# Four-layer kernel on one core: two groups of the middle layer one tile earlier, and two additions issued later in their tile

## The edit

In the hosting passes the last two groups of layer 2 start in tiles 19 and 22 and not in 20 and 23, and the last three output steps lie in tiles 22, 25 and 26 and not in 23, 26 and 27. On VectorE the two additions that follow the four scaling products are no longer issued right behind these, but after all the other pieces of the tile. In tile 28 that is behind the low half of the split product and the low parts of the next pass's positions. In tile 2 the scaling is the last piece already, so there the order stays.

```diff
-L2_START = [6, 8, 10, 12, 14, 17, 20, 23]
+L2_START = [6, 8, 10, 12, 14, 17, 19, 22]
 QT_STEP = [22, 28, 30]
-OUT_STEP = [9, 11, 13, 15, 17, 20, 23, 26, 27]
+OUT_STEP = [9, 11, 13, 15, 17, 20, 22, 25, 26]
...
                         tt(t, t, psum[:, pair + q, :], ALU.mult).then_inc(S["scaled_ready"], 1)
+
+            def add_half(y, i):
+                h = 2 * y + i
                 for q in range(2):
                     dve.wait_ge(S["scaled_ready"], 4 * h + 2 * q + 2)
                     xv = xtv(batch(y))[:, 1, (2 * i + q) * CHUNK:(2 * i + q + 1) * CHUNK]
...
                 for item in turns_last(n):
                     turn(item)
+                for kind, k, i in turns_first(n) + turns_last(n):
+                    if kind == "z":
+                        add_half(k, i)
                 if t in (0, 2) and y < NL and hosted(y) is not None:
                     sum_rows(y - 1, t // 2)
```

## The computation

```python
def layer1_and_3(x, gamma):
    q = xs.reshape(B, C*R*R, hw)
    energy = einsum('bci,bcj->bij', q, q)
    d = sqrt(diagonal(energy))
    attn = softmax(energy / (d[:, :, None] * d[:, None, :]))
    out = gamma * einsum('bcj,bij->bci', q, attn) + xs
def layer2(pair):
    gate = sigmoid(pair @ W_gate + b_gate)
    left = pair @ W_left + b_left + (pair @ W_eq + b_eq)
    out = left * sum(pair @ W_right + b_right, axis=2) * gate
    out = out @ W_out + b_out
    return layer_norm(out + pair, ln_scale, ln_bias)
```

## Where the time went without the edit

| | |
|---|---|
| median of 3 runs | 2571.63 us (2569.55 to 2580.17) |
| the profiled execution | 2580.86 us, span 2579.1 us |
| TensorE (PE) busy | 2500.2 us, 97% |
| PE weight loads (PEld) busy | 1797.3 us, 70% |
| VectorE (DVE) busy | 1469.6 us, 57% |
| ScalarE (ACT) busy | 1238.9 us, 48% |
| GpSimd (POOL) busy | 475.6 us, 18% |

### One profiled run, no edit

The page is one execution under the profiler, slowest core; times in us unless marked ns, Lnnn a source line. Parts: engine busy times, 40 slices in busy tenths (PEclk is TensorE's granted clock), DMA queues, the critical chain, the costliest instruction groups (busy, mean ns, idle before and its releaser), DMA issues. The chain is left out here.

```text
span 2579.1 us, 34525 instructions
## 1 busy us (share of the span) xinstructions
PE 2500.2 (97%) x12772; PEld 1797.3 (70%) x12776; DVE 1469.6 (57%) x2291; ACT 1238.9 (48%) x2166; POOL 475.6 (18%) x463
## 2 busy tenths in 40 slices
PE   8999999999999999987999999999999999999998
PEld 6765556655566556643688878878888888787886
DVE  3355534556255643556546678676464567867744
ACT  3233443344333443335456465565564646646554
POOL 3110101010111001000001254252020214415401
PEclk9999999999999999988899999999999999999999
DMA  3000000000000000110140310403406022031151
GB/s 98 21 25 14 25 13 25 25 25 13 25 25 25 9 17 17 51 40 5 29 66 1 58 25 7 65 13 82 66 28 112 10 40 43 1 55 28 41 75 33
DMA packets 428934, 88.76 MB, mean 34 GB/s; under 512 B 343008, under 2 KB 428768, under 8 KB 428768
## 3 DMA queue, kind: packets, MB, share of 16 engines
q1 hardware_dynamic: 428768, 86.55, 17.3%
HBM read 27.78 MB, written 16.78 MB: 17 GB/s over the span
## 5 line engine op out<-in xcount | busy, mean ns | idle before, releaser
L1534 DVE TENSOR_TENSOR pg<-pexp,pg 128x1024 fp32r<-128x1024 f32 x256 | 339.1, 1324 | 374.5 <-ACT pg L1076 373.0
L1244 DVE TENSOR_REDUCE mpart<-psum 128x2 f32<-128x1024 f32 (+1 forms) x288 | 335.8, 1166 | 371.3 <-PE psum L658 294.7
L1021 ACT ACTIVATE prob<-psum 128x1024 f32<-128x1024 f32 (+1 forms) x288 | 282.2, 982 | 442.2 <-PE psum L690 308.7
L551 PE MATMUL psum<-pg,t_planes 128*128 128x512 f32 x1024 | 416.7, 407 | 3.5 <-DVE pg L1534 3.4
L1076 ACT ACTIVATE pg<-pexp 128x1024 fp32r<-128x1024 f32 x256 | 271.5, 1060 | 296.0 <-PE psum L553 294.9
L553 PE MATMUL psum<-pg,t_planes 128*128 128x512 f32 x1024 | 405.1, 396 | 0.0
L552 PE MATMUL psum<-pg,t_planes 128*128 128x512 f32 x1024 | 404.7, 395 | 0.0
L551 PE MATMUL psum<-planes,w2h 128*128 128x512 f32 x576 | 261.5, 454 | 0.0
L551 PE MATMUL psum<-xn_planes 128*128 128x512 f32 (+3 forms) x640 | 236.3, 369 | 0.6
L552 PE MATMUL psum<-xn_planes 128*128 128x512 f32 (+3 forms) x640 | 232.8, 364 | 0.0
L553 PE MATMUL psum<-xn_planes 128*128 128x512 f32 (+3 forms) x640 | 232.2, 363 | 0.0
(11 more groups left out here) (231 smaller groups left out, 4206.7 us busy)
## 6 DMA issues: line engine op xcount, KB each, us to landing
kept<-kept SPq DMA_DIRECT2D x496, 64.0 KB, 2.3
kept<-stash SPq DMA_DIRECT2D x144, 64.0 KB, 2.3
xin<-in_x SPq DMA_DIRECT2D x32, 256.0 KB, 3.2
obuf<-in_x SPq DMA_DIRECT2D x32, 256.0 KB, 2.8
after_layer<-obuf SPq DMA_DIRECT2D x32, 256.0 KB, 2.4
xt_a<-after_layer SPq DMA_DIRECT2D x4, 1024.0 KB, 7.4
xt_b<-after_layer SPq DMA_DIRECT2D x4, 1024.0 KB, 9.2
out_x<-xt_a SPq DMA_DIRECT2D x16, 256.0 KB, 2.6
```

Source lines behind the costliest of these rows:

```text
L551: mm(o, wh, xh, start=start, stop=False)
L1021: a(prob[:, e % 4, :, w0:], psum[:, exp_bank(g, i):exp_bank(g, i) + 2, w0:], ACT.Exp).then_inc(S["exp_done"], 1)
L1244: red(mpart[:, 2 * tp:2 * tp + 2, kc], psum[:, bank:bank + 2, 0:width], AX.X, ALU.max).then_inc(S["s_drained"], 1)
L1534: tt(Pl[:, n % 2], pexp[:, n % 2], Ph[:, n % 2].bitcast(F32), ALU.subtract).then_inc(S["pl_ready"], 1)
```

## On the chip

Run time went down by 0.54%.

| | before | after |
|---|---|---|
| median | 2574.41 us of 6 runs (2569.55 to 2580.17) | 2559.74 us of 6 runs (2558.43 to 2569.03) |
| profiled execution, span | 2579.1 us | 2567.3 us |
| PE busy | 2500.2 us | 2498.7 us |
| DVE busy | 1469.6 us | 1447.9 us |
| POOL busy | 475.6 us | 465.5 us |

The ratio is 0.9946, with a 95% interval of 0.9931 to 0.9961: faster by 0.54%, some 14 us (14.7 us between the medians), where about 8 us were forecast.

What follows compares the result with a forecast made beforehand. TensorE, busy 97% of the span, was taken as the bound, so only short waits could be won: 6.4 + 2.8 = 9.2 us, less about 1.5, near 8 us, giving 2563.8 us, range 2559 to 2571.

Steps and rivals of the forecast that it cites:

- The sum: Hosting passes: 9.2 us of vanishing tile 28 waits less about 1.5 us of new waits, near 8 us gained.
- 0.7 us wait for the scaled stash: Tile 28, four hosting passes: moving the last output step to tile 26 removes this TensorE wait, 2.8 us in all.
- 1.6 us wait for the positions' low parts: Tile 28, after the positions' transposes: putting the additions behind takes 2.85 us off the path and removes 6.4 us.
- 1 to 2 us of new waits: Tile 22, where output step, transposed group and positions meet: VectorE gets over a tile's work at once; total over four passes.
- third small wait: Behind low parts at the output step in another tile: 1.0 us that goes or changes place.
- The rival: Tile 22: one piece of slack per bank pair, TensorE waits 3 us or more each pass, some 2575 us; no separate chance.

## Review

### Why the prediction was right in direction and short in size

**What the cause was.** The last two groups' earlier tiles made the whole gain. With them alone, and the additions where they had been, the kernel ran at 0.9949 of before (interval 0.9931 to 0.9966) against 0.9946 for both halves of the change. From the transposes of the scaling factors in tile 28 to those of the inverse norms in tile 0 of the next pass TensorE took 10.40 us in both, against 13.13 before. The additions' place alone was worth somewhat over a quarter of it, 3.7 us in the trace and 0.9985 in time, and nothing on top of the other half.

**The sum gave each half a wait of its own: wrong.** It said that the moved layer norm removes the 0.7 us wait for the scaled stash, and the moved additions the 1.6 us wait for the positions' low parts. But both waits hang on one chain on VectorE. With the last layer norm out of tile 27 the scaling starts 0.7 us after TensorE begins the transposes of the factors and not 3.0 us after (1555.94 - 1555.20 and 1557.39 - 1554.43), 2.2 us earlier. Without any wait TensorE wants the low parts 9.03 us after the start of those transposes. They were ready 11.66 us after it in the kernel before (1564.81 + 1.28 - 1554.43), and 8.90 us after it with the groups' tiles moved alone. Of these 2.76 us, 2.22 come from the earlier scaling. The rest comes from the split's low half, which stands in the same chain and took 1.21 us in place of 2.33 (before, GpSimd was still adding when it began; now GpSimd is done at 1552.73 and it begins at 1553.20), less 0.59 us that the additions took longer. By this working, which is an estimate, the earlier scaling by itself would have left a wait of 0.4 us.

Both halves remove the wait for the low parts, so they do not add; the total was not hurt by this, since the sum counted that wait once. What was luck is that GpSimd did not stand in the way, of which the sum said nothing. With the additions moved alone its inverse norms kept TensorE waiting 0.7 us in each hosting pass. In the changed kernel GpSimd's half of the layer norm has left too, and they are ready 1.2 us before TensorE wants them (1565.60 - 1564.36).

**The size of the two waits: 9.2 us by the rows of waits, 10.9 us by the starts of the matmuls.** An idle time in the timeline is counted from the modelled end of the matmul before. Without a wait the next matmul starts before that end. Timeline of PE in tile 28, before and then after:

```profile
1558.10 1.11 PE L773 MATMUL psum<-ident,xt_a 128*128 128x128 f32 x8
1559.92 0.66 PE L861 MATMUL psum<-ident,kept 128*128 128x128 f32 x4 [0.71 <-DVE stash L1289]
...
1564.15 0.40 PE L553 MATMUL psum<-pg,t_planes 128*128 128x512 f32 x1
1566.14 0.66 PE L861 MATMUL psum<-ident,kept 128*128 128x128 f32 x4 [1.59 <-DVE t_planes L1250]
```

```profile
1558.88 1.11 PE L773 MATMUL psum<-ident,xt_a 128*128 128x128 f32 x8
1559.83 0.60 PE L861 MATMUL psum<-ident,kept 128*128 128x128 f32 x4
...
1564.00 0.39 PE L553 MATMUL psum<-pg,t_planes 128*128 128x512 f32 x1
1564.23 0.60 PE L861 MATMUL psum<-ident,kept 128*128 128x128 f32 x4
```

Before, the energies after the first wait started 1.82 us after the transposes ahead of them, after the change 0.95 us: 0.87 us lost where the row says 0.71. The second wait says 1.59 and cost 1.99 - 0.23 = 1.76. The rest, 0.1 us a pass, is slower first matmuls after a wait (0.66 us for four transposes against 0.60).

**A row of 3.4 us was overlooked.** TensorE also waited 0.85 us for the split's low half in tile 25 of each hosting pass. That wait had nothing to do with tile 28. The subtraction that makes this low half ran beside GpSimd's half of a layer norm and took twice its time. VectorE before, and after in the same tile, with GpSimd idle:

```profile
1720.71 2.31 DVE L1534 TENSOR_TENSOR pg<-pexp,pg 128x1024 fp32r<-128x1024 f32 x1 [2.46 <-ACT pg L1076]
```

```profile
1719.08 1.22 DVE L1537 TENSOR_TENSOR pg<-pexp,pg 128x1024 fp32r<-128x1024 f32 x1 [3.22 <-ACT pg L1076]
```

GpSimd before, in that stretch:

```profile
1719.53 1.04 POOL L1669 TENSOR_TENSOR xt_b<-xt_b,rstd 128x512 f32<-128x512 f32 x1
1720.64 1.29 POOL L1671 TENSOR_TENSOR xt_b<-xt_b,ln_b 128x512 f32<-128x512 f32 x1
1721.89 2.28 POOL L1658 TENSOR_TENSOR gl<-ug,gh 128x512 fp32r<-128x512 f32 x1
```

The change moved that layer norm away. That this is what freed the subtraction is read from the two traces; no run tried it by itself. By the starts of the matmuls the wait cost 1.0 us a pass (1723.16 - 1721.92, less the usual 0.23).

**The new waits were put in the wrong tile and too low.** The forecast was 1 to 2 us of new waits where four pieces meet in tile 22. There was none in tile 22, and the third small wait that the sum left open (1.0 us in all) went. The new wait is 0.83 us in tile 20, four times, 1.0 us each by the starts of the matmuls (1692.21 - 1690.98, less the usual 0.23). Group 6 is now transposed in tile 19 and multiplied in tile 20, and the energies of both tiles are taken from stored mirror images, without TensorE. So TensorE is ready for the products 3.2 us after the start of the transposes (1687.98), but VectorE has the low part only 4.1 us after it (1691.37 + 0.69):

```profile
1692.21 0.47 PE L551 MATMUL psum<-th,sqh 128*128 128x512 f32 x1 [0.83 <-DVE tl L1393]
```

With group 6 put back to tile 20 and only group 7 earlier this wait was gone, though 0.6 us for a copy on GpSimd came in its place and the kernel took 2560.05 us, level with the change. So the terms inside a pass, by the starts of the matmuls, were about 0.4 us (the row's 0.25) and 1.0 us out and 1.0 us in. Measured from tile 4 to tile 28 the net is 0.5 us a pass (131.73 - 131.21), 2.1 us in four; the last 0.1 us is not told apart.

**The sum with its measured terms.** Instead of 9.2 less 1.5: 10.9 us at tile 28 and 2.1 us inside the passes, 13.0 us of the 14.7 us between the medians; the interval of the ratio, 10 to 18 us, covers both. The rival, 12 us of new waits in tile 22, did not come. The measured median, 2559.74 us, lay 0.7 us inside the lower end of the range, and the gain of 0.54% just over the bound of 0.5% that had been given 0.12 (0.83 went to a gain below it; the interval takes in both sides).

**What stays open.** A layer norm has a half on VectorE and a half on GpSimd, and both left the way to tile 28. That VectorE's half gave 2.2 of the 2.76 us is read from the starts; that the faster low half is owed to GpSimd's half is read from the timelines, and no run moved one half without the other. With only VectorE's additions moved, GpSimd's chain became the next limit (0.7 us a pass), and with GpSimd's additions held back behind VectorE's the kernel became 13 us slower, most of it through late inverse norms. So both engines were within a microsecond or two of holding TensorE up.

### What to carry to other kernels

- Two waits that hang on one chain are not two gains. Ask of each part of a change how early it makes the last link, and compare that with all deadlines behind it, each counted as if no wait stood in front of it; then look on the other engines for the chain that comes next.
- Price a gap of TensorE by the starts of the matmuls on both sides against the same pair without a wait, not by the idle time alone, and go through every row of waits in the stretch, also those that the change does not aim at.
- Before two dependent pieces are moved to neighbouring tiles, look at what TensorE does between them there: a tile of half the work is half the slack.

### What the runs showed of the hardware

- A VectorE addition of two 128x512 float32 operands in SBUF took 0.68 us, and 1.3 to 1.86 us while GpSimd read and wrote SBUF. The scaling products beside them, with one operand in PSUM, kept their 0.65 to 0.69 us in all 64 cases, also while GpSimd added. GpSimd pays too: its additions took 1.28 to 1.33 us in the changed kernel, and up to 2.3 us with the additions' place alone moved, where they met VectorE's. The order counts: VectorE's 128x1024 subtraction took 2.3 us where it began behind a GpSimd addition, and kept its 1.2 us in cases where it began first and GpSimd's instruction took 2.0 to 2.2 us. The Trainium skill, "SBUF — State Buffer", section "SBUF: two separate sides", says that a VectorE instruction with two SBUF inputs and a GpSimd instruction that reads SBUF exclude each other on a shared pair of ports for a whole instruction. The traces agree, by which operands suffer and by who is stretched.
- VectorE was busy 21.7 us less after the change with the same 2291 instructions. 18.7 us of it are in the subtractions of L1534 (339.1 us before, 320.4 after), and before the change 32 of the 33 that took over 1.3 us overlapped an instruction of GpSimd. So most of it is waiting that is counted as busy time.
- The 16 executions of the kernel before lay between 2571.2 and 2581.1 us, and the faster ones had the higher mean granted clock of TensorE: 0.991 to 0.992 up to 2574.6 us, 0.986 to 0.988 from 2578.7 us on. In the traces of these kernels the clock differs where layer 0 gives way to the passes. TensorE is busy 50 to 52 of the 65 us from 1180 to 1245 us. From 1230 to 1240 us the granted clock was 0.50, that is 1.2 GHz, in the profiled executions of both before and after, and 0.90 in that of the kernel with the groups' tiles alone; from 1250 us on it was 1.00 in all three. That last kernel's first two sets of transposes for the inverse norms lie 14.0 us apart, against 17.7 and 18.9 us in the others. This hides a gain of 0.5% in single runs, and distances within a trace after 1380 us do not see it.
